# A graph network's attention stage: the first layer norm's average moved behind the node-row matmuls in TensorE's order

**Profiler page.** The page is one execution under the profiler, slowest core; times in us unless marked ns, Lnnn a source line. Parts: engine busy times, 40 slices in busy tenths (PEclk is TensorE's granted clock), DMA queues, the critical chain, the costliest instruction groups (busy, mean ns, idle before and its releaser), DMA issues.

```text
span 2967.4 us, 68988 instructions
## 1 busy us (share of the span) xinstructions
PE 2824.1 (95%) x18191; PEld 2268.3 (76%) x18191; DVE 2206.7 (74%) x5255; ACT 1726.8 (58%) x3935; POOL 1837.3 (62%) x1901
## 2 busy tenths in 40 slices
PE   5869999999999979999999899999999899999998
PEld 5656777777777758888888788888888777777776
DVE  5249998999999846666666566666665799999997
ACT  2425666666666755555555455555555466666666
POOL 1047755555555017777777577777776777777772
PEclk9979999999999989999999999999999999999999
DMA  8975666555656337888888678888887788878875
GB/s 257 374 239 161 183 170 168 169 169 166 169 168 172 99 118 220 236 236 236 235 237 237 204 217 237 236 236 234 237 235 209 204 218 220 220 219 217 220 216 150
DMA packets 551444, 619.40 MB, mean 209 GB/s; under 512 B 69622, under 2 KB 443964, under 8 KB 551206
## 3 DMA queue, kind: packets, MB, share of 16 engines
q1 hardware_dynamic: 437644, 467.67, 52.2%
q0 software_dynamic: 61936, 124.72, 17.8%
q10 hardware_dynamic: 51744, 25.70, 2.9%
HBM read 411.58 MB, written 206.22 MB: 208 GB/s over the span
## 4 chain that ended last, share of the span: by engine, by line
PE 51%; POOL 17%; issue 13%; DVE 10%; DMA 5%; ACT 2%; DVEq 1%; SPq 1%; POOLq 0%; ACTq 0%
POOL rows_b L1388 15%; PE bank L1504 4%; PE bank L1496 4%; DMA hs_table<-hs_out 4%; PE bank L1488 4%; PE bank L1000 4%; PE bank L1511 4%; PE bank L1513 4%; PE bank L1524 3%; PE bank L1026 3%; PE bank L1014 3%; PE bank L1006 3%; PE bank L996 3%; PE bank L1038 3%; DVE fstats L1613 3%
## 5 line engine op out<-in xcount | busy, mean ns | idle before, releaser
L1388 POOL DMA_INDIRECT rows_b<-y_table,idx_b x1416 | 1347.1, 951 | 598.1 <-issue 416.4
L973 POOL DMA_INDIRECT frows_b<-hs_table,fidx_b x472 | 480.6, 1018 | 436.9 <-DVE fpre_b L1174 189.2
L1630 DVE TENSOR_TENSOR pre_b<-bank,rows_b 128x512 f32<-128x512 f32 x354 | 243.6, 688 | 234.9 <-issue 153.9
L1488 PE MATMUL bank<-psi_dst_s,xt_b 128*128 128x128 f32 x2832 | 381.2, 278 | 28.2 <-issue 12.4
L1496 PE MATMUL bank<-z_b,to_slot 128*128 128x128 f32 x2832 | 384.5, 279 | 7.1 <-DVE pre_b L1630 6.2
L1504 PE MATMUL bank<-to_node,m_b 128*128 128x128 f32 x2832 | 375.8, 276 | 2.9 <-ACT m_b L1566 2.0
L1488 PEld LDWEIGHTS bank<-psi_dst_s,xt_b 128*128 128x128 f32 x2832 | 350.6, 195 | 30.9 <-issue 25.7
L1644 DVE TENSOR_TENSOR xnew_b<-bank,xt_b 128x424 f32<-128x424 f32 x354 | 208.5, 589 | 208.9 <-ACT bank L1558 207.7
L1554 ACT COPY agg_b<-bank 128x424 f32<-128x424 f32 x354 | 182.5, 515 | 305.7 <-PE bank L1504 298.1
L1558 ACT ACTIVATE bank<-bank,phi_b_col 128x424 f32<-128x424 f32 x354 | 208.2, 588 | 258.2 <-PE bank L1513 258.1
L1496 PEld LDWEIGHTS bank<-z_b,to_slot 128*128 128x128 f32 x2832 | 346.9, 193 | 14.6 <-issue 12.3
(11 more groups left out here) (161 smaller groups left out, 4772.5 us busy)
## 6 DMA issues: line engine op xcount, KB each, us to landing
dl_b<-dloc_d SPq DMA_DIRECT2D x354, 256.0 KB
xt_b<-xT SPq DMA_DIRECT2D x354, 212.0 KB
xT<-xnew_b SPq DMA_DIRECT2D x236, 212.0 KB
y_table<-yrow_b SPq DMA_DIRECT2D x236, 192.0 KB
fdl_b<-dloc_d SPq DMA_DIRECT2D x118, 256.0 KB, 4.3
xt_in<-in_xT SPq DMA_DIRECT2D x98, 256.0 KB, 4.9
hs_table<-hs_out ACTq DMA_DIRECT2D x98, 256.0 KB, 6.8
fx_b<-in_xT SPq DMA_DIRECT2D x118, 212.0 KB, 3.9
```

The costliest lines, as they stand in the source:

```text
L973: nc.gpsimd.indirect_dma_start(frows_b[:, i.slot(AHEAD), k, :], None, hs_table, bass.IndirectOffsetOnAxis(ap=fidx_b[:, i.slot(AHEAD), k:k ...
L1388: nc.gpsimd.indirect_dma_start(rows_b[:, i.slot(UNROLL), k, :], None, table, bass.IndirectOffsetOnAxis(ap=idx_b[:, i.slot(UNROLL), k:k + 1 ...
L1488: last = nc.tensor.matmul(wide[0][:, b * D:(b + 1) * D], xt_b[:, i.slot(UNROLL), FROM[b]:FROM[b] + WIN], psi_dst_s[:, l, :], start=True, s ...
L1630: v.tensor_tensor(pre_b[:, j.slot(2), :], wide[1][:, 0:K * D], rows_b[:, j.slot(UNROLL), :, :].rearrange("p k d -> p (k d)"), ALU.add).the ...
```

**Old kernel.**

| | before |
|---|---|
| time, median of 3 runs | 2967.96 us (2967.76 to 2969.2) |
| profiled execution, its own time | 2969.21 us |
| profiled execution, span of the trace | 2967.4 us |
| TensorE (PE) busy | 2824.1 us, 95% |
| VectorE (DVE) busy | 2206.7 us, 74% |
| ScalarE (ACT) busy | 1726.8 us, 58% |
| GpSimd (POOL) busy | 1837.3 us, 62% |
| mean granted TensorE clock | 0.984 |
| stretch 420 to 560 us, in the attention stage | PE 138.99, DVE 126.95, ACT 95.57 us busy of 140; clock 1.00 |

**Computes.**

```python
h_src = (x @ W_src).reshape(N, H, D)
h_dst = (x @ W_dst).reshape(N, H, D)
h_src_e = h_src[src]
e = leaky_relu(h_src_e + h_dst[dst], 0.2)
s = einsum('ehd,hd->eh', e, attn)
exp = exp(s - segment_max(s, dst)[dst])
alpha = exp / (segment_sum(exp, dst)[dst] + 1e-08)
msg = (h_src_e * alpha[..., None]).reshape(-1, H * D)
out = segment_sum(msg, dst) @ W_out + b_out + x
out = layernorm(out) * gamma + beta           # the first norm of the stage
x = layernorm(x + out)                        # the second norm of the stage
# then three message-passing layers on x, and a last layer norm
```

**Change tried.** In each step TensorE issues the matmul of the first average behind the four matmuls of the node rows instead of directly behind the second centring. Its waits, operands and signal are the same, and no other engine's program is changed.

```diff
                     pe.wait_ge(h_s2, b.n(1))
                     wait(pe, h_x1, b.n())
                     nc.tensor.matmul(c2_p[:, 0:BN], centre[:], sum1_b[:], start=True, stop=True).then_inc(h_c2, 1)
-                if a.live():
-                    pe.wait_ge(h_sq1, a.n(1))
-                    wait(pe, h_ln1, a.n())
-                    nc.tensor.matmul(var1_p[:, 0:BN], average[:], sq1_b[:], start=True, stop=True).then_inc(h_v1, 1)
                 if i.live():
                     pe.wait_ge(h_x_in[i.slot(8)], i.use(8, 1) * 16)
                     wait(pe, h_hdev, i.n())
...
                         last = nc.tensor.matmul(hd_p[:, k * D:(k + 1) * D], fx_b[:, i.slot(AHEAD), FROM[k]:FROM[k] + WIN],
                                                 w_dst_s[:], start=True, stop=True)
                     last.then_inc(h_hd, 1)
+                if a.live():
+                    pe.wait_ge(h_sq1, a.n(1))
+                    wait(pe, h_ln1, a.n())
+                    nc.tensor.matmul(var1_p[:, 0:BN], average[:], sq1_b[:], start=True, stop=True).then_inc(h_v1, 1)
                 if j.live():
                     pe.wait_ge(h_hdev, j.n(1))
                     pe.wait_ge(h_slot, j.n(1))
```

**Predicted.** TensorE was taken to bound the attention stage at 7.28 us a batch; losing 0.27 would leave 7.01, but a new ring holds about 7.17. So 0.11 us less, times 110, is 12 us: 2956 us, range 2944 to 2969.

**After the run.** Run time stayed within half a per cent, down by 0.17%.

The changed kernel takes 2962.54 us (median; 2959.19 to 2965.41) against 2967.76 us of the kernel before, run beside it: 0.9983 of the time, 95% interval 0.9977 to 0.9989, 5.2 us less. The span of the profiled execution is 2962.8 us (before 2967.4).

A forecast was written before the change was run, and what follows sets the result against it.

The forecast's parts named there:

- The price of the wait at the first average: TensorE, attention stage: late square and open weight load lengthen the pitches around the first average, costing 0.27 us a batch.
- The new place of waiting: TensorE, attention stage: after the change the second centring waits, until VectorE finishes the batch; period about 7.17 us.
- The length of the ring: Attention stage, second centring through node rows, first average and VectorE to the next second centring: 7.10 to 7.31 us.
- The first average to the norm: Part of the ring from the first average on TensorE to the first norm on VectorE: 2.15 to 2.25 us.
- VectorE's part: Part of the ring from VectorE taking up the first norm to its finishing the batch: 3.25 us.
- the handover: Last part of the ring, beside second centring, node rows, average to norm and VectorE: an estimated 0.1 us.
- the sum: Attention stage: 0.11 us less a batch, times 110 batches, is 12 us; other stages untouched.
- The likeliest outcome named: Whole kernel: faster by over 0.2%, chance 0.62; within 0.2% had 0.22, slower 0.16.

**Why the prediction held its direction and over-counted the gain.**

**The cause.** In the kernel before, TensorE bounds the attention stage, and the first average cost it 0.27 us of every batch, since its input came late and its weights could not load ahead. Moving the average behind the node rows takes that away, but puts the 0.89 us of the node rows into a ring of TensorE, ScalarE and VectorE that turns once a batch: second centring, node rows, first average, Ln and Exp, VectorE's products up to the second norm's last step, which frees the bank for the next second centring. That ring takes 7.22 us, between TensorE's own 7.06 and the old 7.32 (means of sixteen batches). So only 0.09 of the 0.27 us are gained, 9.09 us over the stage, and the pauses at the turns of VectorE's loop, which now reach TensorE almost whole, take 3.81 us of it. With the average only half way into the node rows, TensorE's own 7.06 us were reached and the kernel took 2942.37 us, 0.9915 of before; with the average 0.89 us further back, behind the edge rows, the step grew by 0.89 to 8.12 us and the kernel took 3053.86 us.

**The price of the wait at the first average: right.** It was put at 0.27 us a batch. With the average between the second and the third of the four node-row matmuls, where neither the centrings nor the average wait, the steps are 0.265 us shorter than before (117.20 - 112.96 over 16).

**The new place of waiting: right.** The forecast was that the second centring would wait for VectorE's last step. In the trace after, it starts 0.15 us behind that step's end, the distance from the group ahead of it is 0.85 instead of 0.71 us, and the node rows follow 0.78 us later.

**The length of the ring: slightly too short.** It was put at 7.10 to 7.31 us, with 7.17 taken as the likeliest; it is 7.22. The first average to the norm came in at the lower bound, 2.15 us, and VectorE's part at 3.25 as read. The second centring's 0.78 us lay in the upper half of its 0.71 to 0.82, and the handover, an estimate of 0.1 that no row showed, measured 0.15. The second centring now waits in the ring, so the 0.71 us of a group that does not wait was not to be had there. On the other side the step before was taken from one batch, 7.28 us, and its mean is 7.32. The two errors, 0.05 and 0.04 us, nearly cancelled, which was luck: 0.09 instead of 0.11 us a batch. With VectorE's loop written out in both kernels the gain over the stage is 9.09 us instead of the 12 forecast, which had also counted 110 steps: the first three and the last eleven of the 117 together gain nothing.

**What the sum left out: the turns of VectorE's loop.** This step failed: the sum multiplied an undisturbed step and put the turns at nothing. VectorE stops some 2 us (1.94 to 2.55) at each of the four turns of its loop over 16 batches. Before, two reserves covered part of it: TensorE came to the second centring 1.02 us after VectorE had made way, and VectorE itself had 0.32 us of idle time in that step. After the change 0.12 and 0.01 us of them are left, and the pause goes through to TensorE. The four turns cost the stage 4.36 us before and 8.17 us after, by the same kernels with the loop written out. The 3.81 us between them take the 9.09 us down to the 5.28 measured. The pause stood in VectorE's timeline before the change; a period taken from undisturbed batches alone does not hold it.

**The chances.** The time of 2956 us was forecast with a range of 2944 to 2969 us, which holds 2962.54, but it also holds the 2967.96 us of the kernel before, so that the range says little about the mechanism. The likeliest outcome named was faster by over 0.2%; by the measured 0.17% (0.11 to 0.23) it lies just inside the band of no more than 0.2%.

With VectorE's loop written out, its pauses of 1.94 to 2.19 us in the changed kernel are gone and the queue that brings instructions moves 71 packets instead of 80. The Trainium skill, page "Runtime: NRT & Kernel Launch", section "Instruction fetch mechanics", says that a taken branch to code outside the pages held on chip must wait for a DMA fetch of its target. The runs agree so far as they go; that the pause is the fetch itself and nothing else of the turn was not separated.

Not tried: a second bank for the second centring, which should open the ring at the wait on the bank. All eight banks that the kernel allocates are in use in this stage.

**What to carry to other kernels.**

Moving an instruction back in one engine's order to hide its wait puts all that it moves behind into every ring that runs through it. Add up such a ring with its handovers and with the open weight load at its stall, and compare it with the bounding engine's own step: the gain ends at the longer of the two, so a move just far enough (here two matmuls of four, 2942.37 us) can be worth several times the full one (2962.54 us, from 2967.76 before). Then look for rare pauses of the other engines, such as the turn of a loop: slack that a shorter step uses up, on the bounding engine or on the one that pauses, may have been covering them.

**What the runs showed of the hardware.**

The turn of VectorE's loop of sixteen batches cost it 1.94 to 2.55 us each time in the kernels before and after. With VectorE's program for the stage written out there was no such pause at all, and the longer program moved fewer packets of instructions than the loop, 71 instead of 80.

A pair of 424-column fp32 passes whose first weights loaded ahead took TensorE 0.71 us from its start to the next group; where the second centring had to wait and its weights began to load only 0.04 us ahead of its matmul, it took 0.78 us.
